# Gates of a small mixture of experts sent over the partitions by DMA, and batches 2 and 3 turned together

## The chip, the cores and the metric

The kernel runs on all 8 cores of one Trainium2 chip. Each core computes 4 of the 32 batches and none talks to another. The metric is the device time in microseconds of the slowest core. The engines of a core are named as in the profile: PE (TensorE, matrix products), PEld (its weight loads), DVE (VectorE), ACT (ScalarE), POOL (GpSimd), SP (SyncE, which issues DMAs here).

## The reference

For each batch (100 tokens of width 128): a layer norm, cross attention with 16 heads of width 8, then a second layer norm and a mixture of experts.

```python
x = x + tanh(g_xattn) * (causal_attention(layernorm(x), ctx) @ Wo.T + bo)
tokens = layernorm(x)
logits = tokens @ router_w.T                       # 8 experts
topk_vals, topk_idx = top_k(logits, 2); weights = softmax(topk_vals)
out_e = gelu(tokens @ w1[e]) @ w2[e]               # 128 -> 256 -> 128
x = x + tanh(g_ffn) * sum over the two chosen e of weights * out_e
```

All eight experts are computed for every token. A gate per token and expert (zero where the expert wasn't chosen) multiplies the expert's output.

## The kernel before, in words

A core holds 400 tokens in 4 batches of 100 (`T` = 400, `TH` = 200, `TB` = 300). Every engine has its program written out by hand in order, with semaphores between them; nothing is planned by a tool.

**Loads.** SP issues x, half of the context, the small weights and the expert weights in four parts (line 223); ACT issues the rest. ACT rounds each expert's weights (`w_hi`, line 639) and POOL subtracts to get the remainder (`w_lo`, line 290). Expert products are sums of three products: rounded by rounded, rest by rounded, rounded by rest.

**Attention.** There are 8 units, two for a batch, each of 8 heads. For a unit PE computes scores in both orientations (lines 360, 365), DVE takes the row maxima (801), PE adds the offsets (405), ACT takes exponentials (665), and `times_v` (line 409) multiplies by values and by ones, 32 matmuls. DVE takes the reciprocal of the sums (807), `normalise` multiplies in two steps of 64 partitions (813), `project_out` (432) projects, `residual` (816) makes x1. Then come statistics on DVE, a power on POOL (241) and the normalised x1n: on POOL for batches 0 and 1 (299), on DVE for 2 and 3. POOL does the eight weight remainders ahead of these.

**Turn of x1.** `turn_x1(g)` (437) transposes x1n and x1 of a group of batches. The groups are batches 0 and 1, batch 2, batch 3. ACT rounds the turned x1n (682), DVE takes the remainder (840), ACT copies the turned x1 into `acc`, the start of the output sum (686). Around the first turn, PE's order is: third projection, `turn_x1(0)`, `times_v` of the last unit, hidden products of experts 0 and 1 for the first 200 tokens, last projection, `turn_x1(1)`, the products of expert 2, then experts 2, 0 and 1 for batch 2 alone, `turn_x1(2)`, the logits (455), and the first three experts for batch 3.

**Routing.** DVE finds the two best experts (lines 900 to 923), splits the gates into a rounded part and a rest (925, 927). After the first down product PE transposes them (564) and DVE copies them to `gT` (933).

**Expert loop.** For e from 0 to 7, PE does `hidden_of(e + 3)` (six matmuls, line 522) and `down(e)` (six matmuls, line 555). In rounds 1 to 4 it also does two `spread_gate` (573): a product with a column of ones in two rows, which writes one expert's gate to all 128 partitions in PSUM. ACT copies the even ones (742), DVE the odd ones (947), to `gate_all`. ACT computes GELU twice, rounded (`h_hi`, 729) and full (`hidden`, 735), and DVE the remainder `h_lo` (844, 939 for the last expert in halves). `gate_out(e)` (949) multiplies the down product by the gate into one of 3 `gated` buffers, and POOL adds the first six to `acc` (311). DVE adds the seventh (983) and, in two halves, the eighth into `y` (957, 962), and SP stores each half (227).

Of the kernel before, what the change touches and what calls it, by code (L numbers as in the profile page):

```python
# [32 lines left out]
TB = TH + TQ  # L33
# [16 lines left out]
GATED = 3  # L50
HIDS, HALVES, ADDS = 3, 4, E - 2
DOWNS = 3


def build(nc, x_tok, ctx_t, w_kq, w_small, w_exp, y_out):
    with ExitStack() as stack:  # L56
# [71 lines left out]
        gate_hl = sb("gate_hl", [TQ, NB, 2 * E])  # L128
        gT = sb("gT", [128, T], F32R)
        one_row = sb("one_row", [128, E], F32R)  # L130
# [7 lines left out]
        acc = sb("acc", [128, T])  # L138
        y = sb("y", [128, T])

        def head_values(b, h):

            at = VZ + QW * (b * HEADS + h) - h % PLACES * HD
            return vals[:, at:at + QW]

        def head_ones(h):

            at = VZ - h % PLACES * HD
            return ones[:, at:at + QW]
# [10 lines left out]
        X1_GROUPS, X1B, X1_AT = ((0, 2), (2, 3), (3, 4)), (1, 6, 7), 256  # L160


        HB, DB, LB, GB = (2, 4, 0, 2, 0, 2, 0, 2), (6, 4, 5), 6, 7
# [27 lines left out]
        c_one_row, c_gates = sem("c_one_row"), sem("c_gates")  # L191
        b_ps, b_done = sem("b_ps"), sem("b_done")
        f_h, f_hi, f_gelu, f_lo, f_down = sem("f_h"), sem("f_hi"), sem("f_gelu"), sem("f_lo"), sem("f_down")
        f_gated, f_acc, f_y, st_y = sem("f_gated"), sem("f_acc"), sem("f_y"), sem("st_y")
# [21 lines left out]
        def _(sp):  # L216
# [14 lines left out]
        def _(pool):  # L231
# [47 lines left out]
            pool.memset(gT[:, :].bitcast(F32), 0.0).then_inc(c_gates, 1)  # L279
# [15 lines left out]
            for b in range(NB):  # L295
                layer_rstd(var_eps2, rstd2, l2_var, l2_rstd, b, b, b + 1)
                if b < HB2:
# [7 lines left out]
            for e in range(ADDS):  # L305
                pool.wait_ge(f_gated, e + 1)
                if e == 0:
                    pool.wait_ge(acc_done, 3)
                else:
                    pool.wait_ge(f_acc, e)  # L310
# [3 lines left out]
        def _(pe):  # L314
# [83 lines left out]
            def add_offsets(u):  # L398
# [8 lines left out]
                mm.then_inc(s_turned, 1)  # L407

            def times_v(u):
# [11 lines left out]
                for n in range(PLACES):  # L421
                    for j in range(2):
                        at = (2 * i + j) * QW
                        pe.matmul(ps[at:at + QW, OB[b], 0:TQ], head_values(b, (2 * i + j) * PLACES + n),  # L424
                                  probs[:, u % 2, j * PLACES + n, :], start=(n == 0), stop=(n == PLACES - 1))
                    for j in range(2):
                        at = (2 * (1 - i) + j) * QW
                        mm = pe.matmul(ps[at:at + QW, OB[b], SUMS_AT:SUMS_AT + TQ], head_ones(n),  # L428
                                       probs[:, u % 2, j * PLACES + n, :], start=(n == 0), stop=(n == PLACES - 1))
                mm.then_inc(s_out, 1)  # L430

            def project_out(b):
                pe.wait_ge(s_norm, 2 * (b + 1))
# [14 lines left out]
            def logits(b):  # L448
                pe.wait_ge(x1T_l, (1, 1, 2, 3)[b])
                if b == 0:  # L450
                    pe.wait_ge(acc_done, 2)
                    pe.wait_ge(rt_lo, 1)
# [43 lines left out]
            for u in range(1, UNITS):  # L496
# [12 lines left out]
                if u % 2 == 1 and u >= 3:  # L509
                    project_out((u - 3) // 2)  # L510
            turn_x1(0)
            times_v(UNITS - 1)


# [11 lines left out]
            def hidden_of(e):  # L526
# [4 lines left out]
                t0 = TB if e < EARLY else 0  # L531
                add_hidden(e, (0, 1), t0, T)
                if e == 0:
                    pe.wait_ge(x1T_l, 3)
                add_hidden(e, (2,), t0, T).then_inc(f_h, 1)

            def down(e):
# [5 lines left out]
                elif DB[e] == LB:  # L543
                    pe.wait_ge(r_chain, 1)
                else:
                    pe.wait_ge(f_gelu, SPLIT + AHEAD)
# [13 lines left out]
            def turn_gates():  # L560
                pe.wait_ge(g_ready, 2)
                pe.wait_ge(acc_done, 3)
                for b in range(NB):
                    mm = pe.transpose(ps[0:2 * E, GB, tokens(b)], gate_hl[:, b, :], ident[0:TQ, 0:TQ])
                mm.then_inc(g_ps, 1)

            def spread_gate(e):
                if e == 0:
                    pe.wait_ge(g_done, 1)
                    pe.wait_ge(c_one_row, 1)  # L570
                else:
                    pe.wait_ge(b_done, e)
                pe.matmul(ps[:, GB, 0:T], one_row[:, e:e + 1].to_broadcast([128, 128]), gT[:, :],  # L573
                          start=True, stop=True).then_inc(b_ps, 1)
# [3 lines left out]
            add_hidden(0, (0, 1), 0, TH)  # L578
            add_hidden(1, (0, 1), 0, TH)
# [15 lines left out]
            logits(0)  # L595
            logits(1)
            logits(NB - 2)
            pe.wait_ge(x1T_r, 3)
            add_hidden(0, (0, 1), TB, T)
            logits(NB - 1)  # L600
            add_hidden(0, (2,), TB, T).then_inc(f_h, 1)
            for e in range(1, AHEAD):
                hidden_of(e)
            for e in range(E):
                if e + AHEAD < E:
                    hidden_of(e + AHEAD)
                if 1 <= e <= E // 2:
                    spread_gate(2 * e - 2)
# [3 lines left out]
                if 1 <= e <= E // 2:  # L612
                    spread_gate(2 * e - 1)

        @block.scalar
        def _(act):
# [50 lines left out]


# [23 lines left out]
            for u in range(UNITS):  # L692
                exp_scores(u)
                if u < 2:
                    round_kq(6 + u)
                if u + 1 < UNITS:
# [322 lines left out]
```

## Time and profile before

| | us |
|---|---|
| runs, median (lowest to highest) | 70.7 (70.37 to 72.52) |
| profiled execution, its own time | 70.44 |
| its span, slowest core (core 1) | 68.7 |
| spans of the eight cores | 67.5 to 68.7 |
| busy: PE, DVE, ACT, POOL | 58.2, 47.4, 36.6, 34.9 |

The span runs from the first to the last instruction of the core shown; the profiled execution's own time holds also what lies around it. A timeline row has start and duration in us, engine, source line, operation, output and inputs, the number of instructions and, in brackets, how long the engine sat idle before and who ended that. Durations of pipelined matmuls overlap, so the starts tell more than the durations.

### The profile page before, as it was taken

The page shows a single profiled execution, that of the slowest core. Times are in us where ns is not written, and L with a number is a line of the kernel's source. Part 1 is how long each engine was busy: PE and PEld are TensorE (multiplying, and loading weights), DVE is VectorE, ACT ScalarE, POOL GpSimd, SP SyncE. Part 2 cuts the span into 40 slices and gives each one's busy share as a digit, 9 for nine tenths or more (in the row PEclk, how much of TensorE's full clock was granted, in tenths as well). Part 3 has the DMA queues.
Part 4 walks back from the last instruction along what each step waited for, and adds up shares of the span by engine and source line. Part 5 has one row for each costly group of instructions (what it writes and reads, how often), then busy time and mean ns, then how long its engine had stood idle before and what let it go on. Part 6 is the DMA issues. An engine that isn't in the chain of part 4 may idle for free.

```text
span 68.7 us, 1771 instructions; the slowest of 8 cores (67.5 to 68.7 us)
## 1 busy us (share of the span) xinstructions
PE 58.2 (85%) x701; PEld 46.6 (68%) x701; DVE 47.4 (69%) x119; ACT 36.6 (53%) x74; POOL 34.9 (51%) x56
## 2 busy tenths in 40 slices
PE   3997199999999999999599799999999999967100
PEld 1354097686876787688388698999797977747000
DVE  2997169581753998996668941898884946897460
ACT  0730846354559998935339902799849568300000
POOL 5935998086004999999930320410018458367500
PEclk9999999999999999999999999999999999999965
DMA  0789999300000000000000000000000000000012
GB/s 0 204 115 281 312 220 387 136 0 10 0 0 0 10 0 0 10 5 0 14 0 0 0 0 0 10 5 0 0 0 0 0 0 0 0 0 0 0 49 70
DMA packets 1812, 3.15 MB, mean 46 GB/s; under 512 B 196, under 2 KB 1292, under 8 KB 1804
## 3 DMA queue, kind: packets, MB, share of 16 engines
q1 hardware_dynamic: 1372, 2.81, 14.1%
q10 hardware_dynamic: 432, 0.23, 1.2%
q8 instruction: 5, 0.08, 0.5%
q14 instruction: 3, 0.02, 0.1%
HBM read 2.84 MB, written 0.20 MB: 44 GB/s over the span
## 4 chain that ended last, share of the span: by engine, by line
PE 45%; POOL 20%; DVE 8%; DMA 8%; ACT 7%; issue 4%; ACTq 2%; POOLq 2%; DVEq 0%
PE ps L522 17%; POOL w_lo L290 14%; DMA wkq_in<-w_kq 8%; PE ps L321 6%; PE ps L555 5%; PE ps L573 3%; PE ps L360 3%; DVE gated L957 3%; ACT h_hi L729 2%; POOL x1n L299 2%; ACT kq_round L630 2%; DVE h_lo L939 2%; PE ps L355 2%; POOL rstd L241 2%; POOLq L56 2%
## 5 line engine op out<-in xcount | busy, mean ns | idle before, releaser
L311 POOL TENSOR_TENSOR acc<-acc,gated 128x400 f32<-128x400 f32 x6 | 8.6, 1429 | 10.9 <-DVE gated L957 10.7
L290 POOL TENSOR_TENSOR w_lo<-wraw,w_hi 128x512 fp32r<-128x512 f32 x8 | 9.9, 1276 | 4.9 <-ACT w_hi L639 4.9
L801 DVE TENSOR_REDUCE row_max<-ps 100x8 bf16<-100x800 f32 x8 | 7.9, 991 | 3.6 <-PE ps L360 3.4
L665 ACT ACTIVATE probs<-ps 100x800 f32<-100x800 f32 x8 | 6.6, 829 | 2.9 <-PE ps L405 2.9
L729 ACT ACTIVATE h_hi<-ps 128x800 fp32r<-128x800 f32 (+1 forms) x8 | 6.2, 770 | 3.7 <-PE ps L522 3.7
L844 DVE TENSOR_TENSOR h_lo<-hidden,h_hi 128x800 fp32r<-128x800 f32 (+1 forms) x9 | 7.1, 796 | 0.0
L424 PE MATMUL ps<-probs,vals 128*32 128x100 f32 x128 | 7.1, 252 | 0.0
L428 PE MATMUL ps<-probs,ones 128*32 128x100 f32 x128 | 7.0, 251 | 0.0
L241 POOL TENSOR_TENSOR rstd<-var_eps,minus_half 100x1 f32<-100x1 f32 (+1 forms) x6 | 4.1, 683 | 5.3 <-DVE var_eps L758 5.2
L522 PE MATMUL ps<-x1T_hi,w_hi 128*128 128x100 f32 (+2 forms) x28 | 6.5, 313 | 0.4 <-DVE x1T_lo L840 0.4
L630 ACT ACTIVATE kq_round<-ps 128x400 fp32r<-128x400 f32 x8 | 4.0, 502 | 4.0 <-PE ps L321 4.0
L522 PE MATMUL ps<-x1T_hi,w_lo 128*128 128x100 f32 (+2 forms) x28 | 6.1, 300 | 0.0
L522 PE MATMUL ps<-x1T_lo,w_hi 128*128 128x100 f32 (+2 forms) x28 | 6.0, 301 | 0.0
L424 PEld LDWEIGHTS ps<-probs,vals 128*32 128x32 f32 x128 | 5.3, 109 | 0.4 <-issue 0.2
L555 PE MATMUL ps<-h_hi,w_hi 128*128 128x400 f32 (+1 forms) x18 | 4.6, 336 | 1.1 <-DVE gated L957 1.0
L735 ACT ACTIVATE hidden<-ps 128x800 f32<-128x800 f32 (+1 forms) x7 | 5.4, 767 | 0.0
L360 PEld LDWEIGHTS ps<-k_rows,q_rows 32*100 32x100 f32 x64 | 3.4, 161 | 2.8 <-issue 2.0
L428 PEld LDWEIGHTS ps<-probs,ones 128*32 128x32 f32 x128 | 5.3, 109 | 0.0
L462 PE MATMUL ps<-zeros 128*128 128x512 bf16 x11 | 4.2, 535 | 1.2 <-DVE zeros L776 1.2
L522 PEld LDWEIGHTS ps<-x1T_hi,w_hi 128*128 128x128 f32 x28 | 4.4, 190 | 0.7 <-DVE x1T_lo L840 0.5
L321 PE MATMUL ps<-xT,wkq 128*128 128x200 f32 x16 | 3.5, 350 | 1.5 <-ACT xT L634 1.5
L522 PEld LDWEIGHTS ps<-x1T_hi,w_lo 128*128 128x128 f32 x28 | 4.6, 191 | 0.0
(117 smaller groups left out, 144.9 us busy)
## 6 DMA issues: line engine op xcount, KB each, us to landing
wraw<-w_exp SPq DMA_DIRECT2D x4, 512.0 KB, 8.4
xin<-x_tok SPq DMA_DIRECT2D x2, 100.0 KB
y_out<-y SPq DMA_DIRECT2D x2, 100.0 KB, 1.7
small<-w_small SPq DMA_DIRECT2D x1, 197.0 KB, 5.6
wkq_in<-w_kq ACTq DMA_DIRECT2D x2, 64.0 KB, 4.2
cT<-ctx_t ACTq DMA_DIRECT2D x1, 100.0 KB, 3.2
cT<-ctx_t SPq DMA_DIRECT2D x1, 100.0 KB, 5.3
```

The source lines that it names most:

```text
L241: pool.tensor_tensor(out=rs[:, b0:b1], in0=var[:, b0:b1], in1=minus_half[:, 0:b1 - b0], op=ALU.pow).then_inc(s_rstd, 1)
L290: pool.tensor_tensor(out=w_lo[:, e, :], in0=wraw[:, e, :], in1=w_hi[:, e, :].bitcast(F32), op=ALU.subtract).then_inc(w_l, 1)
L311: pool.tensor_tensor(out=acc[:, :], in0=acc[:, :], in1=gated[:, e % GATED, :], op=ALU.add).then_inc(f_acc, 1)
L321: mm = pe.matmul(out, wkq[:, which, 2 * pair + i, :], src[:, half * TH:(half + 1) * TH].rearrange("c (b t) -> c b t", b=HB2), start=True, ...
L424: pe.matmul(ps[at:at + QW, OB[b], 0:TQ], head_values(b, (2 * i + j) * PLACES + n), probs[:, u % 2, j * PLACES + n, :], start=(n == 0), sto ...
L428: mm = pe.matmul(ps[at:at + QW, OB[b], SUMS_AT:SUMS_AT + TQ], head_ones(n), probs[:, u % 2, j * PLACES + n, :], start=(n == 0), stop=(n == ...
L522: mm = pe.matmul(ps[:, HB[e] + f, t0:t1], w[:, e, f * 128:(f + 1) * 128], h[:, t0:t1], start=(i == 0), stop=(i == 2))
L555: mm = pe.matmul(ps[:, bank, t0:t1], w[:, e, FF + f * D:FF + (f + 1) * D], h[:, e % HALVES, f, t0:t1], start=(f == 0 and i == 0), stop=(f ...
L665: act.activation(probs[0:TQ, u % 2, :, :].rearrange("k (j s) q -> k j (s q)", j=2), ps[0:TQ, STB[u % 2]:STB[u % 2] + 2, 0:T], ACT.Exp, sca ...
L729: act.activation(h_hi[:, e % HALVES, :, t0:T], src, ACT.Gelu).then_inc(f_hi, 1)
L801: dve.tensor_reduce(row_max[:, u % 2, :].rearrange("q (j s) -> q j s", j=2), ps[0:TQ, SB:SB + 2, 0:T].rearrange("q j (s k) -> q j s k", k=TQ),
L844: dve.tensor_tensor(out=h_lo[:, e % HALVES, :, t0:t1], in0=hidden[:, e % HIDS, :, t0:t1], in1=h_hi[:, e % HALVES, :, t0:t1].bitcast(F32), ...
```

## The change

- The gates are no longer split. They are transposed in one piece into `gT`, 8 partitions of 400 values, and SP sends each expert's row to all 128 partitions of `gate_all` with one DMA, from SBUF to SBUF. `spread_gate` and `copy_gate` go.
- `times_v` of the last unit stands ahead of `turn_x1(0)`, its exponentials come in two halves (`exp_last`), and the last projection stands one step earlier.
- x1 is turned in two groups: batches 0 and 1, batches 2 and 3. Hidden products of the early experts follow that division. x1n of batch 2 moves to POOL.
- Value and sum products write four column groups with sums in the same partitions as the values, so that `normalise` is one step of 128 partitions; the output weights are reordered to fit.
- ACT rounds the weights from unit 0 on, and loads the table of GELU before the first turn.
- There are 5 `gated` buffers and 4 banks for down products. POOL adds the first three experts to `acc`; DVE adds the others in a second tile `late`, `acc` into that, and the last one into `y`.

```diff
-        X1_GROUPS, X1B, X1_AT = ((0, 2), (2, 3), (3, 4)), (1, 6, 7), 256
+        X1_GROUPS, X1B, X1_AT = ((0, 2), (2, 4)), (1, 7), 256
...
-GATED = 3
-HIDS, HALVES, ADDS = 3, 4, E - 2
-DOWNS = 3
+GATED = 5
+HIDS, HALVES, ADDS = 3, 4, 3
+DOWNS = 4
...
+            sp.wait_ge(g_done, 1)
+            for e in range(E):
+                sp.dma_start(gate_all[:, e, :], gT[e:e + 1, :].unsqueeze(1).to_broadcast([1, 128, T])).then_inc(ld_g[e], 16)
...
-            turn_x1(0)
             times_v(UNITS - 1)
+            turn_x1(0)
...
             add_hidden(0, (0, 1), 0, TH)
+            project_out(NB - 1)
             add_hidden(1, (0, 1), 0, TH)
             pe.wait_ge(x1T_l, 1)
             for e in range(SPLIT):
                 add_hidden(e, (2,), 0, TH).then_inc(f_h, 1)
-            project_out(NB - 1)
-            turn_x1(1)
             pe.wait_ge(acc_done, 1)
             add_hidden(2, (0, 1, 2), 0, TH)
-            pe.wait_ge(x1T_l, 2)
-            add_hidden(2, (0, 1, 2), TH, TB)
-            for e in range(SPLIT):
-                pe.wait_ge(f_gelu, e + 1)
-                add_hidden(e, (0, 1, 2), TH, TB)
-            pe.wait_ge(x1_done, NB)
-            keep_warm(BEHIND, X1B[2])
-            turn_x1(2)
             logits(0)
             logits(1)
+            pe.wait_ge(x1_done, NB)
+            keep_warm(BEHIND, X1B[1])
+            turn_x1(1)
+            pe.wait_ge(x1T_r, 2)
+            add_hidden(0, (0, 1), TH, T)
             logits(NB - 2)
...
                 if e + AHEAD < E:
                     hidden_of(e + AHEAD)
-                if 1 <= e <= E // 2:
-                    spread_gate(2 * e - 2)
                 down(e)
                 if e == 0:
                     turn_gates()
-                if 1 <= e <= E // 2:
-                    spread_gate(2 * e - 1)
...
             def gate_out(e):
 
-                dve.wait_ge(b_done, e + 1)
-                if e >= GATED:
-                    dve.wait_ge(f_acc, e - GATED + 1)
+                dve.wait_ge(ld_g[e], 16)
+                if e == GATED:
+                    dve.wait_ge(f_acc, 1)
...
             for e in range(E // 2):
-                copy_gate(2 * e + 1)
                 gate_out(e)
                 rest_hidden(e + E // 2)
-            for e in range(E // 2, ADDS + 1):
-                gate_out(e)
-            dve.wait_ge(f_gated, ADDS + 1)
+            gate_out(4)
+            dve.wait_ge(f_gated, 5)
+            add_late(0, gated[:, 3, :], gated[:, 4, :])
+            gate_out(5)
+            dve.wait_ge(f_gated, 6)
+            add_late(1, late[:, :], gated[:, 5 % GATED, :])
             dve.wait_ge(f_acc, ADDS)
-            dve.tensor_tensor(out=acc[:, :], in0=acc[:, :], in1=gated[:, ADDS % GATED, :], op=ALU.add).then_inc(f_acc, 1)
+            add_late(2, late[:, :], acc[:, :])
+            gate_out(6)
+            dve.wait_ge(f_gated, 7)
+            add_late(3, late[:, :], gated[:, 6 % GATED, :])
             gate_out(E - 1)
```

## Rows read from the trace of the kernel before

**Rows 1.** The page: busy time and share by engine, DMA share in 40 slices.
```profile
PE 58.2 (85%) x701; PEld 46.6 (68%) x701; DVE 47.4 (69%) x119; ACT 36.6 (53%) x74; POOL 34.9 (51%) x56
...
DMA  0789999300000000000000000000000000000012
```

**Rows 2.** The chain of waits in order of time: start us, us, what.
```profile
21.50 9.91 POOL w_lo L290 x8
...
34.33 0.56 PE ps L445 x4
...
35.72 1.52 PE ps L522 x12
...
39.02 2.21 PE ps L522 x18
...
42.84 0.14 PE ps L455 x2
...
46.83 0.35 PE ps L564 x4
...
52.94 1.09 PE ps L522 x6
```

**Rows 3.** Timelines of PE, ACT and DVE around the first turn of x1.
```profile
33.37 0.46 PE L434 MATMUL ps<-small,attn_t 128*100 128x128 f32 x2 [0.21 <-DVE attn_t L813]
...
34.82 0.28 PE L424 MATMUL ps<-probs,vals 128*32 128x100 f32 x2
...
35.65 0.47 PE L522 MATMUL ps<-x1T_hi,w_hi 128*128 128x200 f32 x2
...
37.21 0.46 PE L434 MATMUL ps<-small,attn_t 128*100 128x128 f32 x2
...
34.93 0.34 ACT L682 ACTIVATE x1T_hi<-ps 128x200 fp32r<-128x200 f32 x1 [1.72 <-PE ps L445]
...
35.79 0.78 DVE L807 RECIPROCAL recip<-ps 128x100 f32<-128x100 f32 x1
36.60 0.55 DVE L813 TENSOR_TENSOR attn_t<-ps,recip 64x100 f32<-64x100 f32 x2
```

**Rows 4.** Timeline of PE, from one expert's second hidden product to the next one's.
```profile
50.27 0.53 PE L522 MATMUL ps<-x1T_hi,w_lo 128*128 128x400 f32 x2
...
51.00 0.34 PE L573 MATMUL ps<-gT,one_row 128*128 128x400 f32 x1
...
53.14 0.53 PE L522 MATMUL ps<-x1T_hi,w_lo 128*128 128x400 f32 x2
```

**Rows 5.** Timelines of POOL and DVE at the end.
```profile
62.15 2.23 POOL L311 TENSOR_TENSOR acc<-acc,gated 128x400 f32<-128x400 f32 x2 [1.00 <-DVE gated L957]
...
64.48 0.58 DVE L983 TENSOR_TENSOR acc<-acc,gated 128x400 f32<-128x400 f32 x1 [1.45 <-POOL acc L311]
64.98 0.36 DVE L957 TENSOR_TENSOR gated<-ps,gate_all 128x200 f32<-128x200 f32 x1
...
66.19 0.37 DVE L962 TENSOR_TENSOR y<-acc,gated 128x200 f32<-128x200 f32 x1
```

**Rows 6.** Instruction groups, gate steps: busy us, mean ns, idle before and its releaser.
```profile
L573 PE MATMUL ps<-gT,one_row 128*128 128x400 f32 x8 | 3.2, 397 | 0.2
...
L947 DVE COPY gate_all<-ps 128x400 f32<-128x400 f32 x4 | 2.3, 575 | 3.3 <-PE ps L573 3.3
...
L933 DVE CAST gT<-ps 16x400 fp32r<-16x400 f32 x1 | 0.6, 562 | 0.2 <-PE ps L564 0.2
```

**Rows 7.** DMA: a store's landing (us to landing), issue of the four expert loads.
```profile
y_out<-y SPq DMA_DIRECT2D x2, 100.0 KB, 1.7
...
2.55 2.19 SPq L223 DMA_DIRECT2D wraw<-w_exp  x4
```

**Rows 8.** Busy time in a stretch of the loads: engines, PEclk, DMA share, GB/s.
```profile
10.30:12.00 1.70, 1.63 (x21) 1.20 (x22) 1.61 (x4) 1.08 (x3) 1.43 (x4) 1.00 1.01 388
```

More of the change, by code:

```diff
@@ L560, in turn_gates @@
             def turn_gates():
-                pe.wait_ge(g_ready, 2)
-                pe.wait_ge(acc_done, 3)
+                pe.wait_ge(g_ready, 1)
+                pe.wait_ge(acc_done, 2)
                 for b in range(NB):
-                    mm = pe.transpose(ps[0:2 * E, GB, tokens(b)], gate_hl[:, b, :], ident[0:TQ, 0:TQ])
+                    mm = pe.transpose(ps[0:E, GB, tokens(b)], gate[:, b, :],
+                                      ident[0:TQ, 0:TQ])
                 mm.then_inc(g_ps, 1)
[L567 to L574, printed above, removed]
             pe.wait_ge(x1T_r, 1)
@@ L666, in exp_scores, with exp_last @@
                                ps[0:TQ, STB[u % 2]:STB[u % 2] + 2, 0:T], ACT.Exp, scale=SCALE).then_inc(s_probs, 1)
+            def exp_last():
+                act.wait_ge(s_out, UNITS - 2)
+                for j in range(2):
+                    act.wait_ge(s_turned, UNITS + j)
+                    act.activation(probs[0:TQ, 1, j * PLACES:(j + 1) * PLACES, :].rearrange("k s q -> k (s q)"),
+                                   ps[0:TQ, STB[1] + j, 0:T], ACT.Exp, scale=SCALE).then_inc(s_probs, 1)
             expand_kq(0)
@@ L690, in _ @@
             act.activation(rT[:, 0:E], router, ACT.Copy).then_inc(rt_hi, 1)
-            for u in range(UNITS):
+            for u in range(UNITS - 1):
                 exp_scores(u)
+                if u == 0:
+                    round_weights(0)
+                if u == 1:
+                    round_weights(2)
                 if u < 2:
                     round_kq(6 + u)
-                if u + 1 < UNITS:
-                    copy_max(u + 1)
+                copy_max(u + 1)
                 if u == 0:
+                    round_weights(1)
                     copy_v(0)
                     copy_v(1)
-                if 1 <= u <= E // 2:
-                    round_weights(2 * u - 2)
+                if u == 2 or u == 3:
                     round_weights(2 * u - 1)
+                    round_weights(2 * u)
+                if u == 4:
+                    round_weights(E - 1)
+            exp_last()
+            act.activation(spare[:, :], mv2[:, 0, 0:1], ACT.Gelu).then_inc(c_spare, 1)
             def gelu_first(e):
@@ L782, in _ @@
                               AX.XY, ALU.add, negate=True).then_inc(c_rows, 1)
-            dve.tensor_tensor(out=one_row[:, :], in0=ident[:, 0:E], in1=ident[:, E:2 * E], op=ALU.add)\
-               .then_inc(c_one_row, 1)
             for half in range(2):
@@ L810, in normalise @@
                 dve.wait_ge(s_recip, b + 1)
-                for i in range(2):
-                    row, other = i * 2 * QW, (1 - i) * 2 * QW
-                    dve.tensor_tensor(out=attn_t[row:row + 2 * QW, b, :], in0=ps[row:row + 2 * QW, OB[b], 0:TQ],
-                                      in1=recip[other:other + 2 * QW, b % 2, :], op=ALU.mult).then_inc(s_norm, 1)
+                dve.tensor_tensor(out=attn_t[:, b, :], in0=ps[:, OB[b], 0:TQ], in1=recip[:, b % 2, :],
+                                  op=ALU.mult).then_inc(s_norm, 1)
             def residual(b):
@@ L959, in gate_out, with add_late @@
                     if e == E - 1:
-                        dve.wait_ge(f_acc, e)
+                        dve.wait_ge(f_late, E - ADDS - 1)
                         dve.wait_ge(f_gated, e + 1 + i)
-                        dve.tensor_tensor(out=y[:, t0:t1], in0=acc[:, t0:t1], in1=gated[:, e % GATED, t0:t1],
+                        dve.tensor_tensor(out=y[:, t0:t1], in0=late[:, t0:t1], in1=gated[:, e % GATED, t0:t1],
                                           op=ALU.add).then_inc(f_y, 1)
+            def add_late(n, one, other):
+                if n:
+                    dve.wait_ge(f_late, n)
+                dve.tensor_tensor(out=late[:, :], in0=one, in1=other, op=ALU.add).then_inc(f_late, 1)
             routing = route()
```

106 lines of the change are left out of this document (45 added, 61 removed).

## The prediction

> **What bounds the kernel now.** I read the page first: the matrix engine is busy 85% of the span, the vector engine 69%, and the DMA engines do nothing between the loads and the store [rows 1]. A share of busy time doesn't say which wait ends last, so the chain of waits comes next [rows 2]. Until about 21 us it is the loads and the attention products. Then GpSimd holds it: eight remainders of expert weights, back to back from 21.50 to 31.41, with the first two normalisations of x1 queued behind them, so that x1 is first turned at 34.33. From there the matrix engine leads: the hidden products of batch 2 alone (39.02, 2.21 us), turn and logits of batch 3, the expert loop. One round of that loop, from one expert's hidden products to the next, goes from 50.27 to 53.14, 2.87 us, in which hidden and down products take 1.09 each; the rest is two gate spreads and the waits around them [rows 2, 4]. The end belongs to the adders: GpSimd adds two experts from 62.15 to 64.39 after the matrix engine is done, and the vector engine, idle for 1.45 us, waits for it. The last add ends at 66.56 [rows 5]. The last gate multiplication begins at 64.98, and from there to the end of the span it takes 3.7 us, both stores included.
>
> The profiled execution took 70.44 us with a span of 68.7, so 1.7 us lie around the span; the median of the runs is 70.7. The sums below are made against 70.44; 0.3 us more would carry them to the median. A measurement of this kernel tells about 2% from no change.
>
> **The parts in and around the attention.** (a) The rounding of weights starts one unit earlier on ScalarE (after the first exponential instead of the second), which frees GpSimd some 1.5 to 2 us sooner than 31.41. This shows only if the turn of x1 can follow; in the new order the last unit's products stand ahead of it. The matrix engine finishes the third output projection at 33.83 and idles to 34.33 [rows 3]; the products of the last unit take 0.8 us (34.82 to 35.6), and with one normalisation instead of two (0.55 us the pair, half of it saved) ahead of that projection the turn begins at 34.3 again. What GpSimd gives back is thus taken up by the products, and nothing is lost. (b) These 0.8 us no longer stand behind the turn, and the last projection, at 37.21 now [rows 3], needs only the reciprocal (0.78) and the normalisation: it comes at about 35.8, 1.4 us sooner. The table load of ScalarE, now behind the first x1 copies, goes ahead of them, where ScalarE waited 1.72 us anyway [rows 3]. (c) Batches 2 and 3 together need 18 matmuls of 200 tokens where 36 of 100 stood. A 200-token one costs no more than a 100-token one (12 in 1.52 us, 18 in 2.21 [rows 2]), so the 18 of batch 2 (2.21 us) go whole. Last residual at 36.6, its statistics, power and normalisation to 38.6, turn to 39.2, rounding and remainder to 40.0, last logits at 40.4: now these end at 42.98 [rows 2]. The lead is about 2.4 us.
>
> **The gates up to the row.** The two steps that split the gates into rounded part and rest go; they don't count, since the transposes stand behind the first down product on the matrix engine. That ended at 46.83 [rows 2] and comes at 44.4 with the lead; transposes 0.35 and the copy 0.56 [rows 6] put the finished row at 45.4 us, where it was 47.8.
>
> **What sends them.** Gone are eight spreads of 0.40 us on the matrix engine and the waits beside them, four copies of 0.58 us on VectorE and four on ScalarE [rows 4, 6]. A round falls from 2.87 to 2.2 us, four rounds save 2.7. Added are eight DMAs on SP, each 128 times 1,600 bytes, 205 KB, together 1.64 MB, where the whole kernel moved 3.15 MB. Issuing them takes 0.55 us each by the four weight loads [rows 7], 4.4 us; behind them on SP stand only the two stores, which come later anyway. On VectorE each gate multiplication waits for its DMA, and behind it stand the remainder of a later expert's hidden values, then the down product that needs that remainder, then the add of the gated expert.
>
> No row shows a DMA that reads one partition, so its rate has two bounds. The upper one is the best stretch of the loads: 388 GB/s with a busy share of 1.01, all 16 engines at work [rows 8]; eight transfers then take 4.2 us. In that stretch the 16 engines fill 128 partitions at 24.3 GB/s for each group of eight. The lower bound is that a source in one partition gives what such a group takes, 24.3 GB/s, however many engines ask for it: 8.4 us a gate and 67.4 us in all, as the DMAs come in order. I take the lower one. What limits here is not the work of the 16 engines, spread evenly over the targets, but the single source, and no row shows more than 24.3 GB/s at any eight partitions; the 388 were reached only with all partitions taking part.
>
> A page's rule speaks against this change as well: the Trainium skill, "SBUF — State Buffer", section "Door 1: The DMA port swizzle", says that eight partitions share one DMA port of about 27.2 GB/s. At that figure the eight gates would take 60.2 us and the time would be about 112 us, an estimate from that page; no run here shows a port's own limit yet. By the same section partitions 0 to 3 and 4 to 7 lie on two ports; if the two halves of the gates ran at once, that would be 30.1 us and a time of about 82.
>
> **The sum.** Row ready 45.4, landing without the transfer 1.4 (a store of 102 KB lands after 1.7 us [rows 7], of which 0.3 is transfer at 388 GB/s), transfers 67.4, last gate at 114.2; then the half multiplications, adds and stores, 3.7 us as now: span 117.9, and 1.7 around it, **119.6 us**. Everything else that the change saves lies under the wait for the gates, except the 2.4 us by which the row is ready sooner. The rewritten sums of experts (GpSimd adds three, VectorE the others in a second tile: four more adds of 0.58 us there, one fewer of its old kind) are costed at nothing: seven of the eight multiplications and their adds are done in the 8.4 us between gates. If that cover is gone, they are what ends the kernel, as in the next case.
>
> **Rivals.** *Sixteen engines read the row at full rate; faster.* The place is the vector engine's wait for each gate. For it: the DMA engines idle from 14 us on [rows 1], and the first gate would land near 47.5, the others 0.55 us apart by the issues, the last by 51.5. Then a round is 2.2 us, the last hidden remainder ends near 55.2 (61.3 now, less the lead of 2.4, the four rounds' 2.7 and about 1 us for its halves, which no gate copy and no add of GpSimd then delays), and VectorE alone carries the end: three whole multiplications, four adds of 0.58, two pairs for the halves (0.7 each, half of 64.98 to 66.56 less a wait [rows 5]), some 5.1 us with the waits, so the last add at 60.3 instead of 66.56. That is 6.2 us less: 64.2 us; up to 67 if the gates come late for the first rounds. Against it: only that all 128 descriptors of a gate, on 16 engines, ask one partition. It decides from 90 GB/s on: the old time is reached when the last gate lands at 65.0, 18.2 us after 46.8. *Between the two.* The source gives what two groups of eight take, 48.5 GB/s: 33.7 us of transfers, 85.9 us. Nothing in the profile shows such a rate, nothing excludes it. *The gates are harmless but the earlier parts don't do what they say*: a new wait in the two-group turn (the first remainder of x1 now behind the reciprocal and normalisation of batch 3, 0.45 us later) or a longer VectorE tail eats the gain: about 70 us. Against it: the removed matmuls were on the chain.
>
> **Numbers.** Gates bound by the source row: 0.50, with a range of its own from 108 to 128 (transfers of 55.8 to 75.8 us, 29.4 to 21.6 GB/s: a row that is in SBUF already may move somewhat faster than loads did, short pieces somewhat slower); 0.05 of it lies beyond, if a single partition gives still less than a group. Full rate, 64 to 67: 0.33. Between: 0.13, of which 0.09 slower, 0.02 the same, 0.02 faster. Harmless but no gain: 0.04. Cases of both signs hold most of the chance, so the range has to reach from 64 to 128, and what it leaves out is below 1 in 10. Slower 0.59, same 0.06, faster 0.35.
>
> **What would show it.** Right: VectorE's gate multiplications each wait for a DMA, 8 us apart; the first lands near 55 us; the DMA rate in the 60 us after the row is ready is flat near 24 GB/s, while the matrix engine stops after its fourth or fifth down product for want of a buffer. Last logits near 40.4 and the gate row ready near 45.4 show the earlier steps; a row ready after 47 shows them wrong. Landings 0.5 us apart and a round of 2.2 us would make the prediction wrong and the first rival right; landings some 4 us apart, the second.

## The result: 111.1 us, and the profile after

The changed kernel takes 111.14 us in the median of its runs (110.06 to 115.29), the kernel before 71.61 beside it; the ratio is 1.565, with a 95% interval of 1.556 to 1.574. The profiled execution of after took 111.82 us with a span of 110.0 on core 3. Some executions of any kernel here run slow, with a lower granted clock and a longer span on the cores of one die; the medians include them, the ratios leave them out. On core 3, which the lines below show, the gate row was ready at 47.4 us, some 2.5 us later than on the others; these have spans of 107.0 to 108.5 and show the same steps that much earlier.

First the page of the kernel after: busy shares, three rows of the 40 slices (2.75 us each), the chain by line, the costliest group, and the DMA issues.

```profile
PE 60.2 (55%) x675; PEld 49.0 (45%) x675; DVE 44.6 (41%) x109; ACT 35.4 (32%) x69; POOL 31.6 (29%) x53
...
PEclk9996799999999999999985555555555555555555
DMA  1899700000000000038888888888888888887512
GB/s 52 141 277 289 271 3 6 0 0 6 0 9 9 0 0 0 3 13 27 27 27 27 28 34 27 27 27 28 53 28 27 27 28 27 28 27 27 26 12 74
...
SPq L224 32%; DMA gate_all<-gT 21%; PE ps L321 6%; DMA wkq_in<-w_kq 6%; PE ps L525 5%; PE ps L360 3%; PE ps L405 3%; PE ps L426 3%; PE ps L355 3%; PE ps L430 2%; PE ps L365 1%; PE ps L437 1%; PE ps L558 1%; PE ps L395 1%; PE ps L497 1%; PE ps L448 1%
...
L938 DVE TENSOR_TENSOR gated<-ps,gate_all 128x400 f32<-128x400 f32 (+1 forms) x9 | 4.7, 527 | 46.9 <-DMA gate_all<-gT 46.9
...
gate_all<-gT SPq DMA_DIRECT2D x8, 200.0 KB, 24.6
```

The engines do the work that they did before: PE's 60.2 us and VectorE's 44.6 stand against 58.2 and 47.4 [rows 1]. What is new is idle time. VectorE sat 46.9 us ahead of its nine gate multiplications, all of it ended by a DMA from `gT`, and over half of the chain is that transfer and its issue. The DMA row is the thing to learn from. Where the row of before had zeros from 14 us on [rows 1], it now has 8s, and under them stands 27 GB/s; in the loads the two 9s went with 277 and 289. The busy share of a DMA engine is thus no measure of what it moves: here it is sixteen engines waiting on one source, as the experiments show. The PE clock shows the consequence: it falls to half (1.2 GHz) once PE has stopped after its fourth down product for want of a bank, and a matmul of 400 tokens that took 0.53 us takes 0.87 from then on, which here costs nothing.

```profile
52.88 0.53 PE L558 MATMUL ps<-h_lo,w_hi 128*128 128x400 f32 x2
...
57.93 1.00 PE L558 MATMUL ps<-h_hi,w_hi 128*128 128x400 f32 x2 [3.42 <-DVE gated L938]
58.73 0.87 PE L558 MATMUL ps<-h_hi,w_lo 128*128 128x400 f32 x2
```

The timeline of VectorE shows the gates one by one (start, duration, what; in brackets the idle time before and who ended it).

```profile
57.21 0.57 DVE L938 TENSOR_TENSOR gated<-ps,gate_all 128x400 f32<-128x400 f32 x1 [8.01 <-DMA gate_all<-gT]
...
65.90 0.57 DVE L938 TENSOR_TENSOR gated<-ps,gate_all 128x400 f32<-128x400 f32 x1 [7.21 <-DMA gate_all<-gT]
...
94.21 0.57 DVE L938 TENSOR_TENSOR gated<-ps,gate_all 128x400 f32<-128x400 f32 x1 [6.29 <-DMA gate_all<-gT]
...
106.32 0.37 DVE L938 TENSOR_TENSOR gated<-ps,gate_all 128x200 f32<-128x200 f32 x1 [3.40 <-DMA gate_all<-gT]
...
107.53 0.37 DVE L943 TENSOR_TENSOR y<-late,gated 128x200 f32<-128x200 f32 x1
```

The gates come 4.6 to 8.7 us apart. From the first issue (47.43) to the last multiplication is 58.9 us for 1.64 MB, and from there to the end of the span 3.7 us. The windows of the same core (length, then for each engine busy time, last the granted clock, the DMA share and GB/s) show how flat the rate is, but for one place:

```profile
65.00:73.00 8.00, 2.34 (x6) 1.82 (x6) 2.11 (x4) 0.00 (x0) 1.72 (x1) 0.50 0.86 27
73.00:76.00 3.00, 2.34 (x6) 1.84 (x6) 0.83 (x1) 0.00 (x0) 1.72 (x1) 0.50 0.87 27
76.00:78.00 2.00, 0.00 (x0) 0.00 (x0) 0.00 (x0) 0.00 (x0) 0.00 (x0) 0.50 0.85 47
78.00:80.00 2.00, 0.25 (x1) 0.28 (x2) 0.97 (x2) 0.00 (x0) 0.00 (x0) 0.50 0.95 48
80.00:82.00 2.00, 2.00 (x11) 2.00 (x11) 0.58 (x2) 0.00 (x0) 0.00 (x0) 0.50 0.81 26
```

That place, 76 to 80 us, is where gate 3 ends and gate 4 begins. The rate is nearly double there, which says that rows 3 and 4 are read at the same time; from row 2 to row 3 it stays at 27. The other seven cores show the same place up to 2 us earlier, as core 1 here, and no second one like it:

```profile
74.00:76.00 2.00, 0.00 (x0) 0.00 (x0) 0.00 (x0) 0.00 (x0) 0.00 (x0) 0.50 0.93 68
```

That is the first hint that the limit belongs to a few neighbouring partitions, not to one.

### The profile page after: what moved, and what is told of

Same layout as the page of the kernel before. It is cut to its first block, busy times and chain, and to the rows that moved or that the text cites. A ratio compares the mean times of both kernels' runs of the same rounds, so it can differ in the third digit from the quotient of the medians.

```text
span 110.0 us, 1706 instructions; the slowest of 8 cores (107.0 to 110.0 us)
## 1 busy us (share of the span) xinstructions
PE 60.2 (55%) x675; PEld 49.0 (45%) x675; DVE 44.6 (41%) x109; ACT 35.4 (32%) x69; POOL 31.6 (29%) x53
## 4 chain that ended last, share of the span: by engine, by line
PE 33%; SPq 32%; DMA 27%; DVE 2%; ACT 2%; issue 1%; ACTq 1%; DVEq 0%
SPq L224 32%; DMA gate_all<-gT 21%; PE ps L321 6%; DMA wkq_in<-w_kq 6%; PE ps L525 5%; PE ps L360 3%; PE ps L405 3%; PE ps L426 3%; PE ps L355 3%; PE ps L430 2%; PE ps L365 1%; PE ps L437 1%; PE ps L558 1%; PE ps L395 1%; PE ps L497 1%; PE ps L448 1%
## 5 line engine op out<-in xcount | busy, mean ns | idle before, releaser
L938 DVE TENSOR_TENSOR gated<-ps,gate_all 128x400 f32<-128x400 f32 (+1 forms) x9 | 4.7, 527 | 46.9 <-DMA gate_all<-gT 46.9
L558 PE MATMUL ps<-h_hi,w_hi 128*128 128x400 f32 (+1 forms) x18 | 6.5, 452 | 18.2 <-DVE gated L938 18.2
L558 PEld LDWEIGHTS ps<-h_hi,w_hi 128*128 128x128 f32 x18 | 4.0, 258 | 20.1 <-issue 20.1
L311 POOL TENSOR_TENSOR acc<-acc,gated 128x400 f32<-128x400 f32 x3 | 5.2, 1719 | 25.0 <-DVE gated L938 25.0
L558 PE MATMUL ps<-h_lo,w_hi 128*128 128x400 f32 (+1 forms) x18 | 6.0, 424 | 0.0
L558 PE MATMUL ps<-h_hi,w_lo 128*128 128x400 f32 (+1 forms) x18 | 6.0, 424 | 0.0
L525 PE MATMUL ps<-x1T_hi,w_hi 128*128 128x200 f32 (+1 forms) x22 | 5.3, 321 | 0.9 <-ACT x1T_hi L675 0.9
L525 PE MATMUL ps<-x1T_hi,w_lo 128*128 128x200 f32 (+1 forms) x22 | 5.0, 307 | 0.0
L321 PEld LDWEIGHTS ps<-xT,wkq 128*128 128x128 f32 x16 | 3.8, 260 | 2.5 <-ACT wkq L609 2.4
L525 PE MATMUL ps<-x1T_lo,w_hi 128*128 128x200 f32 (+1 forms) x22 | 4.9, 309 | 0.0
```

The source lines that it names most:

```text
L321: mm = pe.matmul(out, wkq[:, which, 2 * pair + i, :], src[:, half * TH:(half + 1) * TH].rearrange("c (b t) -> c b t", b=HB2), start=True, ...
L525: mm = pe.matmul(ps[:, HB[e] + f, t0:t1], w[:, e, f * 128:(f + 1) * 128], h[:, t0:t1], start=(i == 0), stop=(i == 2))
L558: mm = pe.matmul(ps[:, bank, t0:t1], w[:, e, FF + f * D:FF + (f + 1) * D], h[:, e % HALVES, f, t0:t1], start=(f == 0 and i == 0), stop=(f ...
```

## The experiments

A time that is given without a ratio comes from one execution.

**What costs the 40 us? The two halves of the change apart.** `before_dma_gates` is the kernel before with the gates left unsplit and sent by eight DMAs from `gT`, and nothing else of the change:

```diff
+            sp.wait_ge(g_done, 1)
+            for e in range(E):
+                sp.dma_start(gate_all[:, e, :], gT[e:e + 1, :].unsqueeze(1).to_broadcast([1, 128, T])).then_inc(ld_g[e], 16)
...
-            def spread_gate(e):
...
-            def copy_gate(e):
```

> The kernel before with the gates' DMAs alone: eight DMAs from eight rows of gT, no spreads. If they alone set the time, the row is ready near 47.5 us, the last gate lands 59 us later at 106.5 to 107, and the time is 112 to 113 us, 2 to 2.5 us above the changed kernel, by the later row. Rival, other parts of the change take a share of the slowdown: clearly under 110 us.

It took 113.35 us, and its gate multiplications show the same wait (us in total, times, longest):

```profile
DVE gated L927 <- DMA gate_all<-gT: 48.0, 8, 7.9
```

`pe_gates` is the opposite: all of the change except that the gates are spread by the matrix engine and copied by ScalarE and VectorE, as before.

```diff
-DOWNS = 4
+DOWNS = 3
...
-                sp.dma_start(gate_all[:, e, :], gT[e:e + 1, :]...)
...
+                pe.matmul(ps[:, GB, 0:T], one_row[:, e:e + 1].to_broadcast([128, 128]), gT[:, :], ...)
...
+                act.activation(gate_all[:, e, :], ps[:, GB, 0:T], ACT.Copy)...
```

> The changed kernel with one part undone: the gates are spread by the matrix engine and copied by VectorE and ScalarE as before (two rows of ones, three banks for down products); all else of the change stays. If the slowdown lies in the gates' DMAs alone, the gate row is ready some 2.5 us sooner than before, the rounds of the expert loop are again 2.87 us, and the end is VectorE's alone (three multiplications, four adds, two halves, 5.1 us after the last hidden remainder near 58.7): 67 to 68 us, about 2.8 us faster than before. Rival, the other parts cost something too (new waits in the turn of two batches, four more adds on VectorE): 70.5 us or more.

The median is 68.76 us against 71.21 of the kernel before beside it. Compared as the ratios are, it is 68.0 against 70.8, a ratio of 0.960. So the DMAs bring the whole loss, and the rest of the change is a gain of some 2.8 us that the loss hides, the size that was expected.

**Is it the source, the number of DMAs, or their size?** `all_partition_source` keeps the eight DMAs of after, their queue, targets and bytes, and changes the source only, to a tile that stands in 128 partitions. What it sends are not the gates, so its output is not the block's:

```diff
-    sp.dma_start(gate_all[:, e, :], gT[e:e + 1, :].unsqueeze(1).to_broadcast([1, 128, T]))
+    sp.dma_start(gate_all[:, e, :], cT[:, :])
```

> The changed kernel with the same eight DMAs, bytes and targets, but each reads a tile that lies in all 128 partitions (the context), so the gates that are used are not the real ones. If the single source row is the cause, the gates land 0.5 to 0.6 us apart from about 2 us after the row, the rounds are 2.2 us, and the time is 64 to 67 us. Rival, eight SBUF to SBUF transfers of 205 KB on one queue are slow as such (targets, descriptors of 1,600 bytes, issue): landings stay several us apart and the time above 80 us.

It took 64.73 us. Page and window of that kernel:

```profile
gate_all<-cT SPq DMA_DIRECT2D x8, 200.0 KB, 3.1
...
48.00:50.00 2.00, 2.00 (x12) 2.00 (x12) 1.87 (x4) 1.57 (x2) 1.63 (x1) 1.00 0.94 318
```

With a share of 0.94 the engines now move 318 GB/s, where after had 0.86 and 0.87 for 27. Nothing but the source differs. This is also the time of the first rival, which the prediction put at 64.2.

`memory_source` writes the eight rows to device memory once and broadcasts them from there:

```diff
+            sp.dma_start(scratch[:, :], gT[:, :]).then_inc(ld_s, 16)
+            sp.wait_ge(ld_s, 16)
-                sp.dma_start(gate_all[:, e, :], gT[e:e + 1, :]...)
+                sp.dma_start(gate_all[:, e, :], scratch[e:e + 1, :].to_broadcast([128, T]))
```

> The changed kernel with the finished gate rows first written to memory by one DMA (12.8 KB) and then sent from there to all partitions by eight DMAs, each reading one row of memory 128 times. If the limit is the port of the eight SBUF partitions, memory as a source does not have it: the hop costs about 2 us, the gates then land under 1 us apart, and the time is 66 to 70 us. Rival, reading the same 1,600 bytes 128 times is slow wherever they lie: the landings stay some 7 us apart and the time is 112 us or more.

It took 68.06 us; VectorE's only new wait is the first gate's, 5.6 us. The row is ready at 44.4, the write done and the first broadcast issued at 46.0, and the first multiplication starts at 51.9, 7.4 us after the row. The median landing is 6.8 us:

```profile
gate_all<-scratch SPq DMA_DIRECT2D x8, 200.0 KB, 6.8
...
DVE gated L942 <- DMA gate_all<-scratch: 5.6, 1, 5.6
```

Reading one row 128 times is no trouble for device memory. The same kernel in four executions:

> The run with memory as the source again, timed: 67 to 68.5 us, 4% under the kernel before, if the one look was typical; within 1% of it if the reads of one row of memory by all cores vary from run to run.

69.09 us in the median of four, above the 67 to 68.5 that was expected, and 0.965 of the kernel before (0.956 to 0.973), which is the 4% that was expected.

**One partition, or a group of them?** Rows 0 to 3 and rows 4 to 7 were given to two queues, SP's and GpSimd's (`halves_on_two_queues`), and then mixed, so that both queues read within the same four rows (`pairs_on_two_queues`).

```diff
-            for e in range(E):                    # SP
+            for e in (0, 1, 2, 3):                # SP; GpSimd sends (4, 5, 6, 7)
+            for e in (0, 1, 4, 5):                # second kernel: GpSimd sends (2, 3, 6, 7)
```

> The changed kernel with the gate DMAs on two queues: rows 0 to 3 from SP, rows 4 to 7 from GpSimd, both from the moment the row is ready. If the limit belongs to a group of partitions and rows 0 to 3 and 4 to 7 lie in different groups (the Trainium skill, SBUF - State Buffer, Door 1), both halves run at once at about 28 GB/s each: 55 GB/s in all, 30 us of transfers, 81 to 84 us. Rival, one limit for everything that these DMAs do (the 16 engines' work on such descriptors, or one for all eight rows): 28 GB/s in all and 111 us as before.

> The same two queues with the rows dealt in another way: SP sends 0, 1, 4, 5 and GpSimd 2, 3, 6, 7, so that at any time both queues read rows of the same four partitions. If the limit belongs to the group of partitions, two queues gain nothing: 28 GB/s and 108 to 112 us. Rival, the limit belongs to the single partition (each row its own 28 GB/s) or to the queue: 55 GB/s and 81 to 84 us, as with the halves.

The halves took 105.84 us, the pairs 113.82. Windows of core 2, the halves first:

```profile
46.00:66.00 20.00, 8.71 (x41) 7.86 (x40) 2.54 (x4) 6.26 (x9) 3.70 (x5) 0.72 0.95 33
...
52.00:60.00 8.00, 2.71 (x9) 1.86 (x7) 1.48 (x2) 1.74 (x3) 1.71 (x1) 0.68 1.03 39
60.00:68.00 8.00, 0.00 (x0) 0.00 (x0) 0.00 (x0) 0.00 (x0) 0.00 (x0) 0.50 0.96 33
68.00:76.00 8.00, 0.00 (x0) 0.00 (x0) 0.00 (x0) 0.00 (x0) 0.00 (x0) 0.50 0.95 36
76.00:84.00 8.00, 0.00 (x0) 0.00 (x0) 0.00 (x0) 0.00 (x0) 0.00 (x0) 0.50 0.77 45
```

and then the pairs:

```profile
46.00:66.00 20.00, 8.72 (x44) 7.81 (x42) 2.94 (x4) 6.49 (x10) 4.11 (x5) 0.76 0.88 28
...
60.00:68.00 8.00, 0.00 (x0) 0.00 (x0) 0.00 (x0) 0.00 (x0) 0.00 (x0) 0.50 0.84 25
68.00:76.00 8.00, 0.00 (x0) 0.00 (x0) 0.00 (x0) 0.00 (x0) 0.00 (x0) 0.50 0.91 27
76.00:84.00 8.00, 3.13 (x10) 3.14 (x11) 3.85 (x6) 0.00 (x0) 3.06 (x2) 0.51 1.00 37
```

The cleanest comparison is the first 20 us of the transfers, 46 to 66 us, in which the pairs are still in rows 0 to 3. The pairs get 28 to 29 GB/s on all eight cores; after, with one queue, gets 27 to 28 on the seven cores whose row was ready in time; the halves get 33 to 44. So two queues that read two different partitions of rows 0 to 3 get together what one queue gets from one partition, and across the two groups they get more. (The 37 of the pairs lies where the queues pass from rows 0 to 3 to rows 4 to 7.) The limit is thus shared by the neighbours that the two queues read, and is not shared between rows 0 to 3 and 4 to 7.

The times say this less well than the rates. The pairs' expected 108 to 112 us was nearly met by the slowest cores, whose spans are 109.7 to 112.0; on the other four they are 102.9 to 103.9. There the rate rises at 66 us and is 41 GB/s until 84, while gate 1 is multiplied only at 84.6 to 85.6. This fits GpSimd's queue having gone on to rows 6 and 7 while SP's was still at row 1, so that both groups were read at once.

The halves' expectation named 81 to 84 us, for the full double rate, or 111, and both missed. Why the rate stays under twice 27 was not settled. A DMA share of 0.95 to 1.03 may mean that the sixteen engines, which serve both queues, are themselves used up, one that waits on the slower group not being free for the other; the 45 GB/s at a share of 0.77 does not fit that well. The two queues are also of different kinds in the profile, SP's a hardware and GpSimd's a software one, and no run put the two halves on queues of one kind. Besides, the time won is less than the rate suggests: gates 4 to 7 took their share of it early, when nobody needed them, and gate 1 was multiplied only at 88 us on core 2.

**One queue, rows that stand further apart.** The hint at 76 us of after says that even one queue reads two rows at once where these belong to different groups. `rows_in_eight_groups` puts gate e into partition 16 e, so that each DMA reads elsewhere than the one before it; the transposes write 128 rows for it, of which 120 are zero:

```diff
-        gT = sb("gT", [E, T])
+        gT = sb("gT", [128, T])                  # gate e in partition 16 * e
...
-                sp.dma_start(gate_all[:, e, :], gT[e:e + 1, :]...)
+                sp.dma_start(gate_all[:, e, :], gT[16 * e:16 * e + 1, :]...)
```

> The changed kernel with gate e in partition 16 e instead of partition e, so that neighbouring DMAs on the one queue read partitions 16 apart. If the engines take the DMAs of one queue in order, each transfer still has all 16 of them at one partition, and nothing overlaps: 7.4 us a gate, 109 to 113 us. If the engines run ahead on one queue, two to four rows are read at once, 40 to 60 GB/s, and the time is 78 to 95 us.

It took 87.28 us, within the second of the two expectations. Its page and three windows of core 0:

```profile
gate_all<-gT SPq DMA_DIRECT2D x8, 200.0 KB, 13.0
...
46.00:50.00 4.00, 4.00 (x24) 4.00 (x23) 0.42 (x1) 2.76 (x5) 0.00 (x0) 1.00 0.88 29
...
58.00:66.00 8.00, 4.34 (x12) 3.79 (x12) 3.16 (x4) 0.00 (x0) 3.32 (x2) 0.50 0.85 54
66.00:74.00 8.00, 2.85 (x12) 2.63 (x12) 2.69 (x5) 0.00 (x0) 0.00 (x0) 0.50 0.83 54
```

It starts at 29, as with one row, and then settles at 54, twice 27: engines run ahead into the next DMA and do not take the DMAs in step. At the end, with few rows left, it falls again (40 GB/s from 76 to 78 us). The Trainium skill, "SBUF — State Buffer", section "Door 1: The DMA port swizzle", puts partitions 0 and 32, 16 and 48 on one port each, so that neighbouring DMAs here alternate between two ports. The measured 54 fits two, but no run here read partitions 32 apart alone, so that part of the table was not tried.

**The repair.** If the group is the limit, a row that stands in many groups removes it, with the same DMAs. In `row_in_sixteen_partitions` VectorE's last gate step writes the eight gates sixteen times side by side, the transposes (still four) turn them into 128 rows, and each DMA reads its row from partitions e, e + 8, ..., e + 120, for eight targets each:

```diff
-                yield dve.tensor_tensor(out=gate[:, :, :], ...)
+                yield dve.tensor_tensor(out=gate_wide[:, :, :, :], ...)          # [TQ, NB, 16, E]
...
-                mm = pe.transpose(ps[0:E, GB, tokens(b)], gate[:, b, :], ...)
+                mm = pe.transpose(ps[:, GB, tokens(b)], gate_wide[:, b, :, :].rearrange("p r e -> p (r e)"), ...)
...
-                sp.dma_start(gate_all[:, e, :], gT[e:e + 1, :].unsqueeze(1).to_broadcast([1, 128, T]))
+                sp.dma_start(gate_all[:, e, :], gT[e:128:E, :].unsqueeze(1).to_broadcast([16, 8, T]))
```

> The changed kernel with one thing different: each gate row stands in 16 partitions, e, e+8, ..., e+120, before it is sent, and its DMA takes the row for each eight targets from another of these. The eight DMAs, their queue, their targets and their size are unchanged, and so is the result. If one partition (or a group of eight) as source sets the rate, the gates land about 1 us apart at most, the first near 47.5 to 48.5 us, VectorE never waits over 1 us for one, and the time is that of the kernel with a source in all partitions, 64.7, plus about 0.5 us for the wider gate multiplication: 65 to 66 us. If broadcasts from SBUF by this queue were slow for another reason (the repeated reading itself), it stays near 111.

65.05 us in the median of five runs (64.68 the lowest), 0.917 of the kernel before (0.911 to 0.922). It is faster than both kernels of the change. Page, then VectorE, SP and a window of core 1:

```profile
gate_all<-gT SPq DMA_DIRECT2D x8, 200.0 KB, 3.8
...
43.36 0.69 DVE L911 TENSOR_TENSOR gate_wide<-gate,gap 100x512 f32<-100x512 f32 x1
...
44.72 0.57 DVE L916 COPY gT<-ps 128x400 f32<-128x400 f32 x1 [0.18 <-PE ps L568]
...
48.02 0.57 DVE L940 TENSOR_TENSOR gated<-ps,gate_all 128x400 f32<-128x400 f32 x1 [0.93 <-DMA gate_all<-gT]
...
53.67 1.18 DVE L922 TENSOR_TENSOR h_lo<-hidden,h_hi 128x400 fp32r<-128x400 f32 x2 [0.18 <-ACT hidden L734]
...
59.94 0.37 DVE L945 TENSOR_TENSOR y<-late,gated 128x200 f32<-128x200 f32 x1
...
45.32 6.34 SPq L225 DMA_DIRECT2D gate_all<-gT  x8
...
50.00:52.00 2.00, 2.00 (x12) 2.00 (x12) 1.92 (x3) 1.57 (x2) 1.86 (x2) 1.00 0.94 251
```

One wait for a DMA is left, 0.93 us; the wide multiplication takes 0.69 us where the narrow one takes 0.19 (`all_partition_source`). VectorE alone then carries the end: multiplications and adds back to back, the last add at 59.94 to 60.31. This is the chain of the first rival: last remainder near 55.2, here 54.85, and last add at 60.3.

**Other ways to send them.** `two_by_pe_six_by_memory` takes the first two gates from the matrix engine and the other six through device memory, whose first landing is thus covered:

```diff
+                if e == 1: spread_gate(0)         # before down(1); spread_gate(1) after it
-            for e in range(E):
+            for e in range(2, E):                 # from scratch, as in memory_source
```

> A version that should beat both kernels: gates 2 to 7 go through memory as in the run with memory as source, gates 0 and 1 are spread by the matrix engine from the unsplit rows (two fp32 products) and copied by VectorE, since the first gate through memory landed 7.4 us after the row was ready and kept VectorE waiting 5.6 us. If that wait was the cost, gate 2 is needed only some 3 us later and the time is 65.5 to 67 us. Rival, the transfers through memory are slow at their start whatever their number, so that gate 2 comes no earlier than gate 0 did: 67.5 us or more.

66.83 us in the median of five, 0.942 of the kernel before (0.936 to 0.947), inside the 65.5 to 67 that was expected. VectorE waits for no gate's DMA, but 2.3 us in two waits for ScalarE's hidden values on core 5. The landing that memory costs is hidden, and yet `row_in_sixteen_partitions` is faster. The likely reason, not tried by itself, is that two rounds still carry a spread and a copy each.

**The other parts of the change.** Both kernels start from `pe_gates`. `pe_gates_old_adds` has the sums of experts as before (GpSimd adds six, three buffers); `pe_gates_turn_first` turns x1 ahead of the last unit's products, as before.

```diff
-GATED, ADDS = 5, 3
+GATED, ADDS = 3, E - 2
```

```diff
-            times_v(UNITS - 1)
             turn_x1(0)
+            times_v(UNITS - 1)
```

> The kernel with gates spread by the matrix engine and everything else of the change (68.8 us), but with the sums of experts as before: GpSimd adds six experts, three buffers of gated values, VectorE adds the seventh. GpSimd then adds two of them behind the last products again and VectorE waits for it, 1.45 us in the kernel before: 1.2 to 2 us more than without it, 0.98 to 0.99 of the kernel before. If the rewritten sums give nothing, it is 0.965 as without it.

> The kernel with gates spread by the matrix engine and everything else of the change (0.966 of the kernel before), but with the first turn of x1 ahead of the last unit's products, as before. By the prediction's step the products ahead of the turn fill an idle place of 0.5 to 0.8 us; without that the turn comes up to 0.8 us sooner but the last projection later: 0 to 0.8 us more, 0.966 to 0.978. If the order is worth nothing, 0.966; if it delays the first turn more than it helps the projection, 0.955 to 0.966.

68.55 us (0.964 of the kernel before, 0.956 to 0.973) and 68.22 us (0.960, 0.955 to 0.964). The 0.966 from which both expectations start is the ratio of the medians; like for like `pe_gates` is at 0.960, and by time neither of the two can be told from it.

The traces tell more, since the same step can be compared on all eight cores. From the copy of the gates to the start of the last add it is 18.6 us on every core of `pe_gates` and 18.9 to 19.0 on every core of `pe_gates_old_adds`, 19.0 also in the kernel before. The rewritten sums are thus worth 0.36 us, not the 1.2 to 2 us of the expectation, which missed. From the first offset matmuls to the copy of the gates it is 30.46 to 30.47 us on the cores of `pe_gates` and 30.63 to 30.64 on those of `pe_gates_turn_first`: the new order of the first turn is worth 0.17 us.

Why the sums bring so little is seen at the end. Without them VectorE does wait for GpSimd again, for the same 1.45 us as in the kernel before [rows 5]:

```profile
60.13 2.23 POOL L311 TENSOR_TENSOR acc<-acc,gated 128x400 f32<-128x400 f32 x2 [0.99 <-DVE gated L964]
...
62.46 0.57 DVE L995 TENSOR_TENSOR acc<-acc,gated 128x400 f32<-128x400 f32 x1 [1.45 <-POOL acc L311]
...
64.16 0.37 DVE L969 TENSOR_TENSOR y<-acc,gated 128x200 f32<-128x200 f32 x1
```

In `pe_gates` (core 7) the same stretch is filled with the adds that VectorE took over:

```profile
61.08 0.58 DVE L979 TENSOR_TENSOR late<-late,acc 128x400 f32<-128x400 f32 x1
...
63.88 0.37 DVE L973 TENSOR_TENSOR y<-late,gated 128x200 f32<-128x200 f32 x1
```

The wait was visible, but removing it moved work into its place and the end by 0.36 us only.

## Why the prediction was right, and where its size was off

**The limiting row: right.** The gates are bound by the rate at which one row can be read; the multiplications each wait for a DMA, 4.6 to 8.7 us apart, PE stops after its fourth down product, and the rate after the row is ready is flat but for one place. `all_partition_source` shows the cause by changing nothing but the source. The limit belongs to a group rather than to the single partition (`pairs_on_two_queues`); for eight DMAs in order on rows 0 to 7 the difference is the one overlap from row 3 to row 4. That the time lies in the whole range of 64 to 128 says little, since that range holds nearly every case; the case of the source row had 108 to 128 of its own, at a chance of 0.50, and all its signs were seen.

**The transfer term: too long by 9.9 us.** Without that the sum is 109.7; the rest to the profiled 111.8 is the row of core 3, ready at 47.4 and not at 45.4. The median of 111.14 lies between. The term that was mis-sized is the rate: it took what a group of eight partitions got in the best stretch of the loads, 24.3 GB/s [rows 8], and so 67.4 us. After shows 58.9 us from first issue to last gate, with the landing of 1.4 taken off 57.5. Two things are in it. The steady rate is 26 to 28 GB/s: the loads' stretch came near the limit and was not at it. And the group's change at 76 to 80 us gives back about 3 us (4 us at 47.5 move what 7 us at 27 do), for which the sum, with its DMAs strictly one after the other, had no room. The Trainium skill, "SBUF — State Buffer", section "Door 1: The DMA port swizzle", gives 27.2 GB/s for such a group; the windows of after agree, and the time of about 112 us that the prediction worked out from that page was nearer than its own sum. The time of about 82 that the prediction worked out for two ports read at once was not reached: one queue overlapped for 4 us only, and `halves_on_two_queues`, at 33 to 44 GB/s in its first 20 us, took 105.84. What was measured is a limit when many read one group; where a stretch of a full-width load shows less, that is a lower bound for it and not the limit.

**The row ready at 45.4: near; it came up to 1.2 us sooner on six cores.** The copy of the gates starts at 43.6 to 44.4 on the cores 0 to 2, 4 to 6 of after, 45.3 and 46.8 on cores 7 and 3, where it was at 46.1 to 47.2; ready is 0.56 later. Counted from the first offset matmuls, whose own start differs from core to core, every core takes 30.5 us to the copy where it took 33.0 to 33.1: a lead of 2.6 us, predicted 2.4. Core 3 is late before that count begins (16.4 us against 13.9 in the kernel before). The single steps (a) to (c) were not tried one by one except the order around the first turn: it is worth 0.17 us, near the nothing that (a) said. The last logits start at 39.0 to 39.8 on six cores and at 40.7 and 42.3 on cores 7 and 3, against 41.6 to 42.7 before; the prediction had their end at 40.4.

**The round of 2.2 us: right.** PE's hidden products of neighbouring experts stand 2.20 us apart in after:

```profile
48.85 0.53 PE L525 MATMUL ps<-x1T_hi,w_hi 128*128 128x400 f32 x2
...
51.05 0.53 PE L525 MATMUL ps<-x1T_hi,w_hi 128*128 128x400 f32 x2
...
53.25 0.53 PE L525 MATMUL ps<-x1T_hi,w_hi 128*128 128x400 f32 x2
```

In `pe_gates`, with the spreads, they stand 2.87 apart, as before [rows 4]. The four rounds make 2.7 us. What the way of the gates costs in all is 0.960 against 0.917 of the kernel before, some 3.1 us, from `pe_gates` to `row_in_sixteen_partitions`.

**The issues: costed too low, without effect.** Eight issues of 0.55 us had been put down as 4.4. From the third on each one holds SP for as long as a transfer takes, which looks like a wait for room in the queue (chain of waits of after):

```profile
48.02 0.58 SPq L224
48.64 4.64 SPq L224
53.33 7.49 SPq L224
60.86 7.61 SPq L224
```

SP was held from 47.43 to 90.32. Only the stores stand behind it, and these came at 107; a load or a store that the kernel needed sooner would have been lost there.

**The end, 3.7 us: right**, in after as in before. **The rewritten sums costed at nothing:** right in after, where they lie between the gates; where they don't, they gain 0.36 us by `pe_gates_old_adds`.

**The rivals.** The first one's sum (64.2) is nearly what two kernels with another source give, 64.73 and 65.05. Its condition, that the engines read the row at full rate, was not met by the change and could have been met for 0.5 us of VectorE. The second (48.5 GB/s, 85.9 us) is nearly `rows_in_eight_groups`, 54 GB/s and 87.3 us.

## What to carry to other kernels

A broadcast by DMA out of one SBUF row, or out of rows in one group of four as rows 0 to 3 here, costs its full written size at about 27 GB/s: 7.5 us for 205 KB, with all sixteen engines at work and with two queues no less than with one. Copy the row into partitions spread over the whole width first (one wider VectorE operation and the transpose that was there anyway cost 0.5 us), or go through device memory if 7 us of delay can be hidden. Before a change removes a visible wait of 1.5 us at the end, ask what the engine that waited will be given to do instead.

## What was not expected of the hardware

- A DMA share of 0.86 or 0.87 went with 27 GB/s from one row and with 251 to 318 from many: the share seems to count waiting as work.
- The issue of a DMA on SP takes 0.54 to 0.58 us for the first two and then up to 7.61 us each, as long as a transfer.
- One queue works on two of its DMAs at once: 47 to 48 GB/s for 4 us at the change from row 3 to row 4, and 54 GB/s from 58 to 74 us with rows 16 apart.
- Two queues on two groups gave 33 to 44 GB/s over 20 us, not 54; the cause stays open.
- Device memory gives the same row 128 times without a visible limit of that kind: 311 GB/s in the best slice of `memory_source`, though with a landing of 6.8 us in the median.
